# Fewer and longer unread TensorE products in the tridiagonalization of a four-layer network

**Profile.** How to read it: one execution, slowest core, us unless ns; L and a number is a source line. 1 busy time by engine, 2 the same in 40 slices (tenths; PEclk the granted TensorE clock), 3 DMA queues, 4 the chain that set the end, 5 groups by cost and what they waited for, 6 DMA issues and landing times. The chain is left out here.

```text
span 2017.3 us, 28216 instructions
## 1 busy us (share of the span) xinstructions
PE 1772.8 (88%) x6999; PEld 1120.4 (56%) x6999; DVE 1321.7 (66%) x5422; ACT 929.8 (46%) x2523; POOL 319.0 (16%) x732
## 2 busy tenths in 40 slices
PE   7999999994766688799966999999999768999998
PEld 5777777772322244332354777777767654555554
DVE  5666665558888879797487888883165584444443
ACT  3673555442733333323222666666666633333322
POOL 1222222220000000000010333333333010000000
PEclk6555777556877799899957999999999876999999
DMA  5000000000000000000000000000000000000000
GB/s 173 1 1 1 1 1 1 1 1 0 0 0 0 0 0 0 0 0 0 30 13 0 1 0 0 0 0 0 0 1 1 1 1 0 11 11 21 10 10 21
DMA packets 14558, 16.04 MB, mean 8 GB/s; under 512 B 1780, under 2 KB 11768, under 8 KB 13816
## 3 DMA queue, kind: packets, MB, share of 16 engines
q1 hardware_dynamic: 14456, 14.95, 2.7%
HBM read 10.75 MB, written 4.19 MB: 7 GB/s over the span
## 5 line engine op out<-in xcount | busy, mean ns | idle before, releaser
L1319 PE MATMUL psum<-wide,Wih 128*128 128x512 f32 (+1 forms) x504 | 325.5, 764 | 118.2 <-DVE win_o L1373 60.1
L1592 PEld LDWEIGHTS psum<-Whh,hT 128*128 128x128 f32 x2048 | 248.3, 192 | 61.7 <-issue 55.4
L1592 PE MATMUL psum<-Whh,hT 128*128 128x128 f32 x2048 | 249.3, 275 | 0.0
L1575 PE MATMUL psum<-wide,Wih 128*128 (+1 forms) x516 | 242.7, 593 | 1.1 <-PEq L1499 1.1
L1319 PEld LDWEIGHTS psum<-wide,Wih 128*128 128x128 f32 x504 | 105.3, 213 | 248.8 <-issue 103.0
L1623 ACT ACTIVATE scaled<-psum,weight 128x128 f32<-128x128 f32 x512 | 145.9, 369 | 125.3 <-PE psum L1592 125.2
L1644 POOL TENSOR_TENSOR total<-total,scaled 128x512 f32<-128x512 f32 x112 | 143.2, 1279 | 244.2 <-ACT scaled L1623 244.2
L233 PE MATMUL psum<-tab 128*128 128x256 f32 x312 | 174.8, 663 | 0.0
L1609 ACT ACTIVATE hT<-psum,b 128x512 f32<-128x512 f32 x258 | 167.7, 696 | 6.9 <-PE psum L1575 5.7
L1322 PE MATMUL psum<-win_o,Whh 128*128 128x512 f32 (+1 forms) x288 | 139.2, 566 | 0.0
L1771 PEld LDWEIGHTS psum<-lstm_state,lstm_V 128*128 128x128 f32 x768 | 99.4, 196 | 68.6 <-DVE lstm_state L1843 55.3
(11 more groups left out here) (545 smaller groups left out, 3237.1 us busy)
## 6 DMA issues: line engine op xcount, KB each, us to landing
out<-x SPq DMA_DIRECT2D x16, 256.0 KB, 3.4
tab<-in_tables SPq DMA_DIRECT2D x1, 1378.5 KB, 6.0
Wih<-in_Wih SPq DMA_DIRECT2D x1, 1024.0 KB, 4.9
Whh<-in_Whh SPq DMA_DIRECT2D x1, 1024.0 KB, 7.1
Wih<-in_W SPq DMA_DIRECT2D x1, 1024.0 KB, 5.9
Whh<-in_W SPq DMA_DIRECT2D x1, 1024.0 KB, 7.9
L_gnn_Wg<-in_L_gnn_Wg SPq DMA_DIRECT2D x2, 64.0 KB, 5.3
L_gnn_W<-in_L_gnn_W SPq DMA_DIRECT2D x2, 64.0 KB, 3.2
```

Source lines behind the costliest of these rows:

```text
L1319: mm = T.matmul(bank[4 * j + gate][:, 0:cols], wih[:, w], at(p, batches, count, i * 2 + j, s), start=True, stop=s == 0)
L1575: T.matmul(bank[2 * (n % 2) + c][:, :], prm["W1"][:, e * HIDDEN + c * N:e * HIDDEN + (c + 1) * N], xnT[:, bass.ds(g, 1), :].rearrange("p a ...
L1592: mm = T.matmul(bank[4 + e % 2][:, at], hT[e % 2][c][:, at], prm["W2"][:, w:w + DIM], start=c == 0, stop=c == 1)
```

**Timings so far.**

| | us |
|---|---|
| median of 3 executions (2014.3 to 2018.8) | 2018.5 |
| profiled execution, its own time | 2019.06 |
| its span, first to last instruction | 2017.3 |
| mean granted TensorE clock over the span | 0.836 |
| L233, the unread products: 312 records, busy | 174.8 |
| L248's product waited for by the update of `Q_` on VectorE (L339), 106 times | 60.4 |
| first and last start of L233 | 17.4 and 460.6 |

**Task.**

```python
x = x + L0_gnn(layernorm(x), adj)      # relu(adj @ (x Wg0 + bg0)), relu(adj @ (h Wg1 + bg1)), window LSTMs
x = x + L0_ffn(layernorm(x))           # 8 experts, the best 2 of them per row
# L1_gnn:
deg = jnp.sum(A, axis=0) + jnp.sum(A, axis=1) - jnp.diagonal(A)
d_inv_sqrt = jnp.where(deg > 0, jax.lax.rsqrt(deg), 0.0)
L_norm = d_inv_sqrt[:, None] * (jnp.diag(deg) - A) * d_inv_sqrt[None, :]
_, U = jnp.linalg.eigh(L_norm)
x = x + einsum(U, relu(einsum(U.T, layernorm(x)) @ W1 + b1) @ W2 + b2)
x = x + L1_ffn(layernorm(x))           # an LSTM-like scan over 128 positions
```

**Modification.** Steps 0 to 52 no longer hold unread products. From step 53 on each gap that holds no product of the first layers has an unread product of 512 columns (`GW` is 512) in place of one of 256.

```diff
     YB = bank[2]
-    AFTER = 256
+    BUSY_FROM = 53
     early = early_layers(sb)
...
             for t in range(STEPS):
-                if not early.products(pe, t, 0):
-                    busy(256)
+                if not early.products(pe, t, 0) and t >= BUSY_FROM:
+                    busy(GW)
                 if t < STEPS - 1:
                     pe.wait_ge(s["qx_ready"], t + 1)
                     T.matmul(YB[:, 0:1], minusA[:], col(QX), start=True, stop=True).then_inc(s["y_ready"], 1)
-                if not early.products(pe, t, 1):
-                    busy(AFTER)
+                if not early.products(pe, t, 1) and t >= BUSY_FROM:
+                    busy(GW)
```

**Effect.** Faster: a run takes 2.2% less time than it did.

The changed kernel took 1973.95 us (median of 4 executions, 1970.77 to 1975.74) beside 2017.18 us for the kernel before, measured along with it; the ratio is 0.9777 with a 95% interval of 0.976 to 0.9795. The forecast was 1977 us with a range of 1956 to 2008. The profiled execution has a span of 1973.5 us, 43.8 us less than before.

What follows compares the result with a forecast made beforehand.

Steps and rivals of the forecast that it cites:

- The premise that 512 columns nearly fit into the gap: Steps from 53 on: at the high clock a 512-column filler costs 1.11 us and fits nearly into the gap.
- The 41 steps: Reduction steps from 217 to 360 us: mostly high clock, about 2.95 us a step instead of 3.49, giving 22 us.
- the 18 behind them: The 18 reduction steps from 360 to 430 us, at 3.9 us each before the change: expected to give some 12 us.
- The last steps: The last nine reduction steps, which hold fillers alone: expected to give about nothing.
- The early steps: Steps before 53: without fillers a needed product starts some 0.5 us earlier, about 0.15 us a step remains, 8 us over 53.
- The other side: Clock stays or falls, about 45 longer fillers each hold their step by 0.86 us, ending near 2046 us; chance of slower 0.10.

**Why the prediction was right, and which of its terms were off.**

**The main cause.** The longer unread products raise TensorE's granted clock in the reduction steps that also carry the first layers. In steps 58 to 98 the clock rose from 0.71 to 0.90 and 41 steps fell from 143.38 to 125.55 us; in steps 99 to 116 it rose from 0.60 to 0.88 and 18 steps fell from 71.52 to 54.89 us. With only this half of the change the kernel took 1978.22 us beside 2014.77 us before (ratio 0.9813). With only the other half, no unread products before step 53, the ratio was 0.999 (0.9965 to 1.0015). With no unread products anywhere it took 2049.74 us, at a clock of 0.54 in steps 58 to 98. So the cause is shown by taking each half alone and by taking the products away. Why longer products have this effect on the clock stays open.

These rows of steps 58 to 98, of the kernel before and of the changed one, hold the argument (after the stretch: its length, busy time of TensorE, its weight loads, VectorE, ScalarE and GpSimd, then the granted clock, the DMA share and the GB/s). VectorE's busy time is nearly the same in both; the clock and the length differ:

```profile
218.19:361.57 143.38, 139.33 (x595) 105.25 (x595) 86.97 (x575) 83.56 (x246) 33.77 (x164) 0.71 0.00 1
```

```profile
210.09:335.64 125.55, 123.17 (x598) 85.85 (x597) 85.34 (x575) 85.08 (x246) 33.78 (x165) 0.90 0.00 1
```

**Longer products, higher clock: the direction was right, the reason given for it is not shown.** The prediction expected the high clock because TensorE would have less idle time. Idle time doesn't order the clock in these traces: in the early steps of the kernel before TensorE was idle for 0.13 of 50 us at 0.50. In steps 99 to 116 it was idle for 0.87 of 54.89 us at 0.88 in the changed kernel, and for none of 61.36 us at 0.75 with the longer products alone. What the runs show is the step from the size of the unread products to the clock.

The premise that 512 columns nearly fit into the gap held: step 62, which holds one unread product, took 2.85 us at the high clock with the short product before and 2.85 us with the long one after.

**The 41 steps and the 18 behind them: 22 and 12 us forecast, 17.8 and 16.6 us measured.** The 41 steps were priced at 2.95 us each and took 3.06, because the clock still fell: six of them took over 3.9 us. The 18 went from 3.97 to 3.05 us each, where 12 us would have meant 3.3. Neither miss is clear of the difference between traces of the same code in these steps: with the longer products alone the gains were 17.8 and 10.2 us, with unread products of 512 columns from step 0 on 26.3 and 13.9 us.

**The last steps, with unread products alone: priced at nothing, and they gave 2.3 us.** These are steps 117 to 124. The clock went from 0.50 to 0.86 there, and the last five of these steps, of 2.98 to 3.84 us before, took 2.67 to 2.93 us. Steps 53 to 57 had no term in the sum at all; they gave 1.6 us.

**The early steps: the mechanism was right, the size a little high.** The prediction saw that a needed product sat behind the short unread one, that its start would come about 0.5 us earlier, and that only some 0.15 us of this would remain because the product after it waits for VectorE. The wait between ScalarE's column and that product fell from 0.65 to 0.06 us; the step fell by 0.12 us, and 53 steps gave 6.6 us instead of 8. The last product of the step (L251) starts 0.26 us after the start of the VectorE instruction whose scalar it takes (L330), instead of 0.52, but its two records last 0.75 us where they lasted 0.63 right behind other work. In whole executions this gain can't be told from their scatter: with this half alone ten executions took 2006.78 to 2019.87 us.

**The total: close, in part by luck.** The forecast sum was 42 us and the medians differ by 43.2. In the two traces the early steps and the 41 steps gave 5.6 us less than forecast, the 18 steps, the last ones and steps 53 to 57 gave 8.5 us more, and 1.1 us was lost behind the reduction, so the misses largely cancel.

**The other side: it did not come.** The risk named was that the clock would stay low and each long product would hold its step by 0.86 us. At the low clock a long product did cost up to 2.05 us, but of steps 58 to 124 only two took 4.69 us and nine others 3.95 to 4.09. The sum given for this side, 2046 us, was also added wrong: 45 times 0.86 us less the 8 us regained, on 2018.5 us, is 2049 us, and the trace of the changed kernel has 50 long products, not 45.

The Trainium skill, "TensorE: Matmul & The Clock Gate", Part 1 (The HAM clock gate), says that the throttled clock is the default and that activity releases it. By that rule the trace agrees in direction: none, short and long unread products gave 0.54, 0.71 and 0.90 in steps 58 to 98.

**What the prediction did not see.** It read the early steps as a place where unread products are useless, because the clock was 0.50 with them. That held for products of 256 columns. With unread products of 512 columns from step 0 on the clock in the first 53 steps was 1.00, they took 158.39 us instead of the 172.86 us without any and the 179.46 us with the short ones, and the kernel took 1956.28 us. Removing the early products was thus the smaller of two gains to be had there: it saves a delay in the queue, while lengthening them raises the clock.

**What to carry to other kernels.**

Before an unread product is judged by whether the clock is high beside it, try its length: in this kernel 256 columns in a gap left the early steps at 0.50 and 512 columns held them at 1.00. Where small dependent steps follow each other, read a filler's price from the step time and not from the delay that it causes in TensorE's queue: with the long filler in the early steps the next needed product started about 0.6 us after its input, and yet the step took 2.96 us, against 3.24 us without any filler. Compare stretches by the same work (a line that runs once a step), and read more than one trace of a kernel whose clock flickers: the same 18 steps took 54.89 us in one trace and 61.36 us in another.

**What the hardware showed unexpectedly.**

A TensorE that is busy without a gap by its records isn't at its high clock for that. In the first stretch below (the kernel before) it was busy for 49.87 of 50 us at 0.50; in the second (unread products of 512 columns from step 0) for 48.67 of 50 us at 1.00. The columns are those of the rows above:

```profile
100.00:150.00 50.00, 49.87 (x150) 36.55 (x150) 34.74 (x210) 38.92 (x177) 13.03 (x60) 0.50 0.00 1
```

```profile
100.00:150.00 50.00, 48.67 (x172) 24.06 (x171) 37.88 (x237) 38.27 (x157) 14.54 (x68) 1.00 0.00 1
```

At half the clock the same product takes nearly twice as long (1.20 us instead of 0.65 for an unread one of 256 columns, 2.05 instead of 1.10 for one of 512) and fills the time, so the busy share of a slow TensorE says little about how much work it was given.
